# Fifty more filler products of TensorE in twelve waits of a four-layer transformer kernel

## The chip, the cores and the metric

One Trainium2 chip; the kernel runs on all eight of its cores, two dies of four cores each (cores 0 to 3 and 4 to 7). Each core computes one of the eight sequences, and no core waits for another. The metric is the time of the slowest core on the device, in microseconds (us). Each core has TensorE (PE in the profile, its weight loads PEld), VectorE (DVE), ScalarE (ACT), GpSimd (POOL) and SyncE (SP), which run their own lists of instructions and meet at semaphores. TensorE's clock is granted at one of two levels, 1.2 or 2.4 GHz; the profile gives it as a share of full speed, 0.50 or 1.00.

## The reference

x is 8 x 512 x 128. Four layers follow one another, each with adaptive layer norms and gates from a conditioning vector:

```python
h = _layernorm(x, axis=-1) * (1 + ca) + sa
x = x + ga * attention(h)
h = _layernorm(x, axis=-1) * (1 + cb) + sb
x = x + gb * feed_forward(h)
```

The attentions are a linear attention (layer 0), a recurrent one with data-dependent decay (layer 1), a causal softmax attention with 16 heads of width 8 (layer 2) and a full softmax attention with 8 heads of width 16 (layer 3). The feed-forward parts are an expert choice with 16 experts to a group (layer 0), the best two of eight experts with SiLU (layer 1), the best two of eight low-rank adapters on a dense SiLU network (layer 2), and a selective block (layer 3): a router weighs all 512 tokens, the 64 best are ranked, gathered, normed, sent through a small causal attention and a GELU network, and put back. For the two parts that the change touches outside the attentions:

```python
# layer 1: best two of eight experts
scores = jax.nn.softmax(xf @ gate_w, axis=-1)
top_scores, top_idx = jax.lax.top_k(scores, 2)
scale = zeros.at[rows, top_idx].set(top_scores)
# layer 3: ranking
weights = (x @ router_w)[..., 0] + router_b[0]
topv, topi = jax.lax.top_k(weights, 64)
sel_idx = jnp.sort(topi[:, :63], axis=1)
x_sel = x[bidx, sel_idx]
hn = rmsnorm(x_sel, ln1)
```

## The kernel before

A core holds its sequence as 128 channels by 512 tokens. The program is written by hand, engine by engine: `first_pe` and `second_pe` (and their like for the other engines) call the parts in the order of the layers, and all waits are semaphores. Every weight is loaded early or during earlier parts.

Filler products. `warm(key)` (L387) and `fill(bank, n)` (L394) issue matmuls of two tiles of zeros, 128 x 128 by 128 x 256 in bf16, into a bank of PSUM that nobody reads at the time; `warm` takes the number from the table `WARM` and the bank from `place["bank"]` (in the profile's rows L392 is the matmul of `warm`, L396 that of `fill`). They signal no semaphore. Each `warm(key)` stands just ahead of a wait of TensorE. 406 of `warm`'s run in the kernel before.

Layer 1's experts, `f1_pe` (L1105): after the first four products with weights (`up`, L1107 and L1108) comes `warm("f1 2")`, for which the table has no entry, and a wait for the scales that VectorE makes in small steps (`top2` and L1182 to L1193); then L1137 transposes them.

The attentions, `att_pe` (L1351) with `att_act` and `att_dve`: the scores of a pair of heads are computed twice, first as queries by keys (L1438) only to find the maximum of each query, on VectorE (L1550 in the causal one, L1553 in the full one), then, seven steps later (`LAG`), as keys by queries (L1392) with the maximum inside, which ScalarE turns into exponentials (L1483); the products with the values follow (L1410). A step n covers a quarter of the queries of one pair of heads. `warm(f"att{width} {n} scores {e}")` stands ahead of the wait for VectorE's maximum of the step before. Every fourth step VectorE splits the maxima (L1562, L1568) and TensorE turns them (L1421) into the bank `X_BANK`. From step `LAG` on `place["bank"]` is None, so `warm` does nothing. At half of the steps the bank of the values' products is copied out (L1468 on ScalarE) and used anew, with one step without a product; this is step 25 in the causal attention. L1542 is VectorE's first K stack at the start of an attention, L1574 its product with the denominators at the end.

The ranking, `f3_pe` (L1849) with `f3_dve`: VectorE makes each token's weight (L1996, L1999), the table of later ties (L2004) and four tables of comparisons (L2009, L2010); TensorE sums them in columns (L1863 and, once for each table j, L1868) into the ranks; VectorE turns the ranks into one-hot rows (L2012). TensorE gathers the tokens (L1876), transposes the one-hot rows (L1879) and sums the columns of the mask (L1885), while VectorE copies the tokens out (L2016), norms them with two small steps on ScalarE (up to L2025), and TensorE transposes the normed rows (L1893). `warm("f3 eq")`, `warm(f"f3 beaten {j}")` and `warm("f3 1")` stand ahead of the waits for the ties, the tables and the one-hot rows.

Of the kernel before, what the change touches and what calls it, by code (L numbers as in the profile page):

```python
# [207 lines left out]
for _sem, _names in SHARED.items():  # L208
# [18 lines left out]
}  # L227


def build(nc, d, out):  # L230
    with ExitStack() as ctx:
# [5 lines left out]
        def sem(name):  # L237
            name = PLACE.get(name, (name,))[0]
            if name not in sems:
                sems[name] = ctx.enter_context(nc.semaphore(name))  # L240
            return sems[name]
# [37 lines left out]
        f1 = f12[:, 0:NES * EW].rearrange("p (n f) -> p n f", f=EW)  # L279
# [107 lines left out]
        def warm(key):  # L387

            if place["bank"] is None:
                return  # L390
            for _ in range(WARM.get(key, 0)):
                nc.tensor.matmul(ps[place["bank"]][:, 0:256], zerosb[:], zerosb_wide[:], start=True, stop=True)  # L392

        def fill(bank, n):  # L394
            for _ in range(n):
                nc.tensor.matmul(ps[bank][:, 0:256], zerosb[:], zerosb_wide[:], start=True, stop=True)  # L396
# [862 lines left out]
        nmax, nrest = [small2[:, 0:8], small2[:, 8:16]], small2[:, 16:24]  # L1259
        spread_o = wide2[0:64, 0:2].rearrange("p a b -> p (a b)")  # L1260
        LAG, PV_LAG, RING = 7, 2, 4
        S_BANK, X_BANK, PV_BANK = (4, 5), 6, 7
        FIRST_BANKS = ((0, 1), (2, 5))

# [21 lines left out]
        def units_of(width):  # L1286

            return width // 8
# [62 lines left out]
        def att_pe(pe, width, a, value_copy):  # L1351
# [23 lines left out]
            for n in range(steps + LAG + PV_LAG + 1):  # L1375
# [38 lines left out]
                if m is not None:  # L1414

                    warm(f"att{width} {n} maximum")
                    pe.wait_ge(sem("att_pm"), pb + m + 1)
                    if m == 0:
                        pe.wait_ge(sem("att_stA"), 3 * a + 2 * BUILT[width] - units_of(width))
                    for t in range(NT):  # L1420
                        i = nc.tensor.matmul(ps[X_BANK][:, 128 * t:128 * t + 128], max_part[:, m % 2, t, :], identb[:], start=True, stop=True)  # L1421
                    i.then_inc(sem("att_m"), 1)
# [153 lines left out]
        def a2_pe(pe):  # L1576
            att_pe(pe, 8, 0, "a2_vc")
            warm("a2 1")
            pe.wait_ge(sem("att_norm"), at("att_norm", 1))
            nc.tensor.matmul(ps[2][:], wout2[:], oT[:], start=True, stop=True).then_inc(sem("a2_out"), 1)  # L1580
# [197 lines left out]
        def a3_pe(pe):  # L1778
            nc.tensor.matmul(ps[7][:], onesb[0:96, :], bias_parts[:, 384:512].rearrange("p (o n) -> p o n", o=1).broadcast_to([96, NT, 128]),
                             start=True, stop=False, skip_group_check=True)  # L1780
            first_stacks_pe(pe, 16, 1, 0)
            place["bank"] = 6
            warm("a3 0")
            pe.wait_ge(sem("ln_h2"), at("ln_h2", 6))
            for t in range(NT):
                i = nc.tensor.matmul(ps[7][:, 128 * t:128 * t + 128], h3[:, 128 * t:128 * t + 128], wv3[:], start=False, stop=(t == NT - 1),
                                     skip_group_check=True)
            i.then_inc(sem("a3_v"), 1)
            att_pe(pe, 16, 1, "a3_vc")
            warm("a3 1")  # L1790
            pe.wait_ge(sem("att_norm"), at("att_norm", 2))

            for r in range(8):
                i = nc.tensor.matmul(ps[3 + r // 4][0:64, 128 * (r % 4):128 * (r % 4) + 128],
                                     oT[:].rearrange("p (a r) -> p r a", r=8)[:, r, :], ident, start=True, stop=True)
            i.then_inc(sem("a3_ot"), 1)
            warm("a3 2")
            pe.wait_ge(sem("a3_soA"), at("a3_soA"))
            pe.wait_ge(sem("a3_soD"), at("a3_soD"))
            for hd in range(H3N):  # L1800
                i = nc.tensor.matmul(ps[5][:, 64 * hd:64 * hd + 64], spread_o[:, 128 * hd:128 * hd + 128], ident[0:64, 0:64], start=True, stop=True)
            i.then_inc(sem("a3_out"), 1)
# [25 lines left out]
        beaten = wide2[:, 4:6].rearrange("p a b -> p (a b)").bitcast(BF16).rearrange("p (n t) -> p n t", t=T)  # L1828
# [638 lines left out]
```

## Time and profile before

| | |
|---|---|
| median of 3 runs (340.72 to 342.45) | 341.14 us |
| the profiled execution | 340.89 us |
| its span on the slowest core (core 3) | 339.2 us |
| spans of the eight cores | 333.9 to 339.2 us |
| PE busy | 309.4 us (91%) |
| DVE busy | 197.9 us (58%) |
| ACT busy | 150.6 us (44%) |
| POOL busy | 37.4 us (11%) |
| filler products (L392) | 406, 56.7 us busy |

The profile is of one execution, with rows for every core; where no core is named it is the slowest, core 3. The time of an execution is the span from the first to the last instruction of the slowest core and the 1.7 us around it. A busy TensorE says little here, as the filler products count as busy; what counts is which wait ends last, and how long the same work takes on cores that were granted another clock.

### The profile page before, as it was taken

The page shows a single profiled execution, that of the slowest core. Times are in us where ns is not written, and L with a number is a line of the kernel's source. Part 1 is how long each engine was busy: PE and PEld are TensorE (multiplying, and loading weights), DVE is VectorE, ACT ScalarE, POOL GpSimd, SP SyncE. Part 2 cuts the span into 40 slices and gives each one's busy share as a digit, 9 for nine tenths or more (in the row PEclk, how much of TensorE's full clock was granted, in tenths as well). Part 3 has the DMA queues.
Part 4 walks back from the last instruction along what each step waited for, and adds up shares of the span by engine and source line. Part 5 has one row for each costly group of instructions (what it writes and reads, how often), then busy time and mean ns, then how long its engine had stood idle before and what let it go on. Part 6 is the DMA issues. An engine that isn't in the chain of part 4 may idle for free.

```text
span 339.2 us, 5821 instructions; the slowest of 8 cores (333.9 to 339.2 us)
## 1 busy us (share of the span) xinstructions
PE 309.4 (91%) x2308; PEld 175.2 (52%) x2308; DVE 197.9 (58%) x533; ACT 150.6 (44%) x259; POOL 37.4 (11%) x82
## 2 busy tenths in 40 slices
PE   7799999999898988989889999999998999978996
PEld 4577588558773453333224643446533222867774
DVE  1636745377566768687681367752679650354863
ACT  2233152437344562666676224223645687231141
POOL 5500001300000007132232000000040000000000
PEclk9789998999999999899799999999999999997999
DMA  6998009400044015600000300000242000000000
GB/s 163 318 320 230 3 8 252 160 38 4 4 130 171 1 42 150 181 2 1 0 3 2 124 0 1 0 2 0 81 155 77 0 0 3 0 0 3 0 2 31
DMA packets 14366, 22.56 MB, mean 67 GB/s; under 512 B 3799, under 2 KB 11961, under 8 KB 13626
## 3 DMA queue, kind: packets, MB, share of 16 engines
q1 hardware_dynamic: 14048, 22.04, 21.7%
q8 instruction: 18, 0.29, 0.3%
q10 hardware_dynamic: 290, 0.14, 0.2%
q14 instruction: 10, 0.08, 0.1%
HBM read 18.77 MB, written 4.46 MB: 68 GB/s over the span
## 4 chain that ended last, share of the span: by engine, by line
PE 69%; DVE 19%; ACT 6%; issue 3%; DMA 1%; DVEq 0%; ACTq 0%
PE banks L1410 10%; PE banks L392 8%; PE banks L1438 5%; PE banks L412 3%; PE banks L1392 3%; DVE banks L1550 3%; PE banks L416 3%; PE banks L1632 2%; PE banks L1633 2%; DVE small L1553 2%; DMA const<-in_const 1%; PE banks L588 1%; PE banks L1421 1%; PE banks L1118 1%; PE banks L562 1%
## 5 line engine op out<-in xcount | busy, mean ns | idle before, releaser
L392 PE MATMUL banks<-zerosb_wide,zerosb 128*128 128x256 bf16 x406 | 56.7, 280 | 1.3 <-POOL zerosb_wide L2382 1.3
L392 PEld LDWEIGHTS banks<-zerosb_wide,zerosb 128*128 128x128 bf16 x406 | 39.4, 101 | 15.1 <-issue 6.0
L1483 ACT ACTIVATE wide<-banks 128x1024 f32<-128x1024 f32 (+3 forms) x48 | 38.6, 811 | 14.8 <-PE banks L1392 13.5
L1410 PE MATMUL banks<-wide 128*64 128x512 f32 (+3 forms) x192 | 41.4, 520 | 0.0
L1550 DVE CUSTOM_DVE_ANT_0 banks<-banks,const 128x128 f32<-128x128 f32 (+3 forms) x64 | 30.3, 514 | 10.5 <-PE banks L1438 10.2
L1438 PE MATMUL banks<-tiles 128*128 128x512 bf16 (+4 forms) x96 | 26.4, 339 | 6.6 <-DVE small L1550 3.8
L1438 PEld LDWEIGHTS banks<-tiles 64*128 64x128 bf16 (+1 forms) x96 | 7.6, 94 | 31.5 <-DVE small L1550 12.4
L1553 DVE TENSOR_REDUCE small<-banks 128x1 f32<-128x512 f32 x32 | 20.4, 685 | 5.5 <-PE banks L1438 5.3
L1392 PE MATMUL banks<-tiles 128*128 128x512 bf16 (+4 forms) x96 | 21.7, 333 | 0.8 <-ACT tiles L1494 0.7
L426 ACT ACTIVATE sq<-banks 128x256 f32<-128x256 f32 x18 | 6.9, 384 | 31.9 <-PE banks L412 31.5
L1410 PEld LDWEIGHTS banks<-wide 128*64 128x64 f32 x192 | 10.2, 138 | 15.3 <-issue 12.9
L1516 POOL TENSOR_SCALAR_AFFINE_SELECT wide<-wide 128x256 f32<-128x256 f32 x32 | 13.0, 406 | 35.9 <-ACT wide L1483 35.9
L439 DVE TENSOR_TENSOR sq<-banks,rstd 128x256 f32<-128x256 f32 x14 | 5.3, 419 | 15.4 <-ACT rstd L432 15.4
L1536 DVE COPY sq<-banks 32x512 f32<-32x512 f32 x4 | 2.8, 690 | 18.3 <-PE banks L1410 18.3
L1505 POOL TENSOR_TENSOR wide<-state,const 128x1024 f32<-128x1024 f32 x2 | 4.8, 2388 | 65.5 <-ACT state L1244 65.5
L1493 ACT ACTIVATE tiles<-banks 2x512 bf16<-2x512 f32 x12 | 7.1, 588 | 10.1 <-PE banks L1421 10.1
L416 PE MATMUL banks<-sq,const 128*128 128x256 f32 x36 | 11.3, 444 | 0.1
L412 PE MATMUL banks<-X,const 128*128 128x256 f32 x28 | 9.6, 476 | 1.4 <-DMA const<-in_const 1.2
L1392 PEld LDWEIGHTS banks<-tiles 64*128 64x128 bf16 (+1 forms) x96 | 5.9, 95 | 9.5 <-issue 3.2
L1717 ACT ACTIVATE wide<-banks 128x512 f32<-128x512 f32 x8 | 4.8, 597 | 12.2 <-PE banks L1633 12.2
L429 ACT ACTIVATE rstd<-banks,const 128x256 f32<-128x256 f32 x18 | 8.2, 474 | 3.8 <-PE banks L416 3.8
L1505 POOL TENSOR_TENSOR wide<-h,const 128x512 f32<-128x512 f32 x2 | 2.6, 1281 | 62.9 <-ACT h L1811 62.9
(477 smaller groups left out, 563.6 us busy)
## 6 DMA issues: line engine op xcount, KB each, us to landing
tiles<-image SPq DMA_DIRECT2D x20, 128.0 KB, 3.1
f<-in_L_ffn_f SPq DMA_DIRECT2D x1, 2048.0 KB, 15.9
f<-in_f_down SPq DMA_DIRECT2D x1, 2048.0 KB, 20.9
turned<-in_f_turned SPq DMA_DIRECT2D x1, 1728.0 KB, 8.6
wide<-in_wmod SPq DMA_DIRECT2D x1, 1152.0 KB, 9.7
f<-in_stack_const SPq DMA_DIRECT2D x1, 1152.0 KB, 10.8
wide<-in_mask SPq DMA_DIRECT2D x1, 1024.0 KB, 5.2
image<-tiles SPq DMA_DIRECT2D x4, 192.0 KB, 3.1
```

The costliest lines, as they stand in the source:

```text
L392: nc.tensor.matmul(ps[place["bank"]][:, 0:256], zerosb[:], zerosb_wide[:], start=True, stop=True)
L412: nc.tensor.matmul(b[v], k("center"), src[:, half_of(v)], start=True, stop=True).then_inc(sem(f"ln_mean{th}"), 1)
L416: nc.tensor.matmul(b[2 + v], mean_m, s[:, half_of(v)], start=True, stop=True).then_inc(sem(f"ln_var{th}"), 1)
L429: nc.scalar.activation(r[:, half_of(v)], b[2 + v], ACT.Ln, bias=k("eps")[:, 0:1]).then_inc(sem(f"ln_log{th}"), 1)
L1392: i = nc.tensor.matmul(banks[:, t_banks(t).start + half, o:T], k_stack[s][r, 128 * j:128 * j + 128], q_stack[s][r, o:T], start=True, stop= ...
L1410: i = nc.tensor.matmul(ps[PV_BANK][64 * half:64 * half + 64, o:T], values[:, c:c + 64], exps[:, ring(v).start + half, o:T], start=v % (ste ...
L1438: nc.tensor.matmul(ps[S_BANK[half]][:, 0:L], q_stack[s][r, 128 * i:128 * i + 128], k_stack[s][r, 0:L], start=True, stop=True, tile_positio ...
L1483: nc.scalar.activation(exps[:, ring(t), o:T], banks[:, t_banks(t), o:T], ACT.Exp).then_inc(sem("att_exp"), 1)
L1505: nc.gpsimd.tensor_tensor(spread_v[:, :, par, :, 32 * par:32 * par + 32], v_now, by_head, ALU.mult).then_inc(sem(made), 1)
L1516: nc.gpsimd.affine_select(exps[:, ring(t), o:o + 128], exps[:, ring(t), o:o + 128], [[0, 2], [1, 128]], ALU.is_ge, 0.0, base=0, channel_mu ...
L1550: nc.vector.tensor_tensor_reduce(ps[S_BANK[half]][:, 0:L], ps[S_BANK[half]][:, 0:L], k("causal")[:, T - L:T], 1.0, -3.0e38, ALU.add, ALU.m ...
L1553: nc.vector.tensor_reduce(top, ps[S_BANK[half]], AX.X, ALU.max).then_inc(sem("att_max"), 1)
```

## The change

It adds entries to `WARM`, raises two, and adds a table `FILLS` with a call of `fill` ahead of the wait for the split maxima, at steps 25 and 33 of the causal attention. In all 50 products more: 11 ahead of the scales of layer 1's experts, 8 in step 4 of the causal attention and 4 in step 4 of the full one, 4 each at steps 25 and 33, 8 more ahead of the ties of the ranking, 2 ahead of each of its four tables, and 3 more ahead of its one-hot rows.

```diff
-    "a3 1": 21, "a3 2": 7, "ln2.4 mean 0": 6, "ln2.4 square 0": 2, "f3 0": 19, "f3 eq": 6, "f3 1": 3, "f3 4": 10, "f3 6": 3, "f3 7 0": 10,
+    "a3 1": 21, "a3 2": 7, "ln2.4 mean 0": 6, "ln2.4 square 0": 2, "f3 0": 19, "f3 eq": 14, "f3 1": 6, "f3 4": 10, "f3 6": 3, "f3 7 0": 10,
     "f3 7 1": 11, "f3 9": 5, "f3 10": 4, "f3 11": 14, "f3 12": 5, "f3 13": 5, "f3 14": 5,
+    "f3 beaten 0": 2,
+    "f3 beaten 1": 2,
+    "f3 beaten 2": 2,
+    "f3 beaten 3": 2,
+    "f1 2": 11,
+    "att8 4 scores 0": 6,
+    "att8 4 scores 1": 2,
+    "att16 4 scores 0": 4,
 }
...
         LAG, PV_LAG, RING = 7, 2, 4
+        FILLS = {(8, 25): 4, (8, 33): 4}
         S_BANK, X_BANK, PV_BANK = (4, 5), 6, 7
...
                     warm(f"att{width} {n} maximum")
+                    fill(X_BANK, FILLS.get((width, n), 0))
                     pe.wait_ge(sem("att_pm"), pb + m + 1)
```

## Rows read from the trace of the kernel before

**Rows 1.** Cores: us from first to last instruction, mean granted clock.

```profile
core 5: 333.9 us, clock 0.995
core 6: 337.6 us, clock 0.980
```

**Rows 2.** Windows, core 3: stretch, us; PE, PEld, DVE, ACT, POOL busy; granted clock; DMA.

```profile
134.80:138.20 3.40, 3.39 (x18) 1.50 (x16) 1.70 (x10) 1.18 (x2) 0.00 (x0) 0.51 0.60 146
165.50:169.00 3.50, 3.50 (x13) 0.72 (x12) 1.80 (x7) 1.84 (x4) 0.41 (x1) 0.51 0.00 0
308.90:312.30 3.40, 3.40 (x18) 3.40 (x18) 1.01 (x6) 0.98 (x3) 0.00 (x0) 0.50 0.00 0
```

**Rows 3.** Windows, core 6, in the causal attention and around the ranking.

```profile
163.80:167.20 3.40, 3.40 (x14) 0.72 (x13) 1.54 (x7) 1.62 (x4) 0.42 (x2) 0.50 0.00 0
303.70:310.50 6.80, 5.75 (x39) 4.93 (x38) 3.12 (x13) 0.86 (x3) 0.00 (x0) 0.50 0.01 2
```

**Rows 4.** Timeline, core 3: start us, us, engine, line, operation, count [idle before <-releaser].

```profile
128.56 0.75 DVE L1542 TENSOR_SCALAR tiles<-banks,const 128x512 bf16<-128x512 f32 x1 [0.64 <-PE banks L1347]
...
163.76 0.59 ACT L1468 ACTIVATE sq<-banks 128x512 f32<-128x512 f32 x1
...
186.89 0.69 DVE L1574 TENSOR_TENSOR sq<-sq,rstd 128x512 f32<-128x512 f32 x1 [0.56 <-ACT rstd L1497]
```

**Rows 5.** Timeline, core 5: the same three instructions.

```profile
126.23 0.75 DVE L1542 TENSOR_SCALAR tiles<-banks,const 128x512 bf16<-128x512 f32 x1 [0.64 <-PE banks L1347]
...
160.36 0.59 ACT L1468 ACTIVATE sq<-banks 128x512 f32<-128x512 f32 x1
...
181.69 0.69 DVE L1574 TENSOR_TENSOR sq<-sq,rstd 128x512 f32<-128x512 f32 x1 [0.56 <-ACT rstd L1497]
```

**Rows 6.** Chain of waits that ended last, core 3: start us, us, engine, line, count.

```profile
158.55 1.01 PE banks L1410 x4
...
165.69 1.91 PE banks L1410 x4
```

**Rows 7.** Timeline, core 3, TensorE in and after the ranking.

```profile
302.80 0.82 PE L392 MATMUL banks<-zerosb_wide,zerosb 128*128 128x256 bf16 x6
305.38 0.25 PE L1863 MATMUL banks<-minusb,wide 128*128 128x1 bf16 x4 [1.77 <-DVE wide L2004]
...
306.30 0.25 PE L1868 MATMUL banks<-onesb,wide 128*128 128x1 bf16 x4 [0.27 <-DVE wide L2010]
...
308.38 1.72 PE L1876 MATMUL banks<-wide,tiles 128*128 128x137 f32 x8 [0.43 <-DVE tiles L2012]
...
313.29 0.27 PE L1893 MATMUL banks<-const,tiles 128*128 128x128 f32 x1
313.40 1.06 PE L1885 MATMUL banks<-tiles,wide 128*128 128x128 f32 x8
```

**Rows 8.** Timeline, core 3, TensorE behind the waits in the experts and attentions.

```profile
106.82 0.39 PE L1137 MATMUL banks<-identb,tiles 128*24 128x128 bf16 x4 [1.58 <-DVE tiles L1189]
...
133.77 0.21 PE L1438 MATMUL banks<-tiles 64*128 64x128 bf16 x1 [0.88 <-DVE small L1550]
134.32 0.23 PE L1438 MATMUL banks<-tiles 64*128 64x128 bf16 x1 [0.35 <-DVE small L1550]
...
164.85 0.40 PE L1421 MATMUL banks<-identb,max_part 128*128 128x128 bf16 x4 [0.50 <-DVE max_part L1562]
...
178.12 0.40 PE L1421 MATMUL banks<-identb,max_part 128*128 128x128 bf16 x4 [0.84 <-DVE max_part L1562]
...
254.81 0.90 PE L1438 MATMUL banks<-tiles 128*128 128x512 bf16 x2 [0.61 <-DVE small L1553]
```

**Rows 9.** Timeline, core 3, VectorE's copy of the gathered tokens and its norm.

```profile
310.21 0.29 DVE L2016 COPY tiles<-banks 128x128 f32<-128x128 f32 x1 [1.88 <-PE banks L1876]
...
312.00 0.29 DVE L2025 TENSOR_SCALAR tiles<-tiles,small 128x128 f32<-128x128 f32 x1 [1.02 <-ACT small L1964]
```

**Rows 10.** Windows, core 1, after step 4 of the causal attention.

```profile
138.60:142.00 3.40, 3.40 (x16) 0.77 (x12) 1.55 (x9) 1.76 (x4) 0.41 (x1) 0.50 0.91 200
```

## The prediction

> **What bounds the kernel now.** The profiled execution took 340.89 us: 339.2 us of span on the slowest core, core 3, and 1.7 us around it. The median of the three runs is 341.14 us, 0.25 us above it, so I sum against 340.89 and add 0.25 at the end. A difference under about 0.5% (1.7 us) can't be told from no change here.
>
> I read the view of the cores first. All eight run the same program on data of the same shapes, and yet core 5 needs 333.9 us and core 6 337.6 us, at granted clocks of 0.995 and 0.980 [rows 1]. The spread goes with the clock, so the next view is that of windows: on core 3 TensorE is granted 0.50 to 0.51 (1.2 GHz in place of 2.4) in three stretches of some 3.4 us that lie behind places the change edits: in the first steps of the causal attention, at its bank change and in the one-hot products after the ranking [rows 2]. Core 6 has the second of them, and a low stretch of 6.8 us around the ranking [rows 3].
>
> What such a stretch costs is read from the start of the same instruction on core 3 and on core 5, which has full clock through both attentions [rows 4, 5]. The first K stack of the causal attention (L1542) starts 128.56 - 126.23 = 2.33 us later on core 3. The copy of the first half's output (L1468) starts 163.76 - 160.36 = 3.40 us later: the first low stretch cost 1.07 us. The last product with the denominators (L1574) starts 186.89 - 181.69 = 5.20 us later: the second cost 1.80 us. The chain of waits shows why: it runs through TensorE there, and four value products of one shape (L1410) take 1.01 us at full clock and 1.91 us at half [rows 6]. So in these stretches the clock, not a wait, sets the end.
>
> Ahead of each fall TensorE had stood in waits for VectorE. In the ranking it waits 1.77 us for the ties (L1863), then 0.27 us for each table of comparisons (L1868, three rows alike) [rows 7]; in step 4 of the causal attention 0.88 us and 0.35 us for the reductions, and ahead of the maximum that starts at 164.85 us (step 25) 0.50 us [rows 8].
>
> **The price of one added product.** Six of them (L392) took 0.82 us at full clock, the last one's 0.27 us tail included: about 0.11 us apiece [rows 7]. At half clock I take 0.21 us, by the ratio 1.91/1.01 [rows 6].
>
> **Part by part, at full clock.** No semaphore, DMA or wait is added or moved; nothing is passed on the queues of SP or GpSimd. The cost is what does not fit in the idle time in front of the same wait:
> - "f1 2": 11 x 0.11 = 1.2 us in the 1.58 us ahead of L1137. Covered by VectorE's chain of small operations; without that cover 1.2 us.
> - Step 4 of the causal attention: 6 x 0.11 = 0.66 us in 0.88 us, and 2 x 0.11 = 0.22 us in 0.35 us. Covered by VectorE's reductions (L1550).
> - FILLS at steps 25 and 33: 4 x 0.11 = 0.44 us in 0.50 us and in 0.84 us. Covered by the splitting of the maxima (L1562). The first is tight: 0.06 us is left.
> - Step 4 of the second attention: 0.44 us in 0.61 us, covered by the reductions (L1553).
> - "f3 eq": 8 more, 0.88 us in 1.77 us. "f3 beaten": 2 each, 0.22 us in 0.27 us; ahead of the first table the wait is shorter than that, but only the last of the four groups is waited for, and each group regains 0.05 us.
> - "f3 1": 3 more, 0.33 us in the 0.43 us ahead of L1876.
>
> So 50 products, 5.5 us of them, cost nothing on the path as long as the clock is full [rows 7, 8]. No row shows an added product inside these waits: the cost lies between nothing and 0.1 us at each of the two tight places (step 25 and the first table). I take nothing, as the waits that end last are longer in every case.
>
> **What comes back.** If the products keep the clock full, core 3 gets back 1.07 us and 1.80 us in the causal attention. The ranking needs another sum, as no core is at full clock throughout it. On core 3 the first gather (L1876) starts at 308.38 us and the transpose of the normed rows (L1893) at 313.29 us, 4.91 us later. Two things lead to L1893. One is TensorE's own queue: 8 + 4 + 16 float32 products; eight alike at full clock took 1.06 us, (1.06 - 0.27) / 7 = 0.11 us apiece, so 28 take 3.2 us. The other is the gather, then VectorE's copy and norm: the gather's 1.72 us shrinks to 8 x 0.11 + 0.16 = 1.05 us, the copy follows 0.11 us later, and from the start of L2016 to the end of L2025 it is 312.00 + 0.29 - 310.21 = 2.08 us, together 3.25 us [rows 7, 9]. So L1893 comes at about +3.3 us: 1.6 us are saved. I take 1.5 us, since the clock may still be low for a part; the bounds are 0 and 1.6. What is late next is the same chain from L1893 on, already at full clock on core 3, which moves as a whole.
>
> "f1 2" and step 4 of the second attention get nothing back on core 3: it was at full clock there. They are insurance, bounded below by 0 and above by what one low stretch cost elsewhere, 1.07 to 1.8 us; I take 0.
>
> Sum: 340.89 - 1.07 - 1.80 - 1.5 = 336.5 us. The other cores must follow, since the slowest counts. Core 6 is next with 337.6 + 1.7 = 339.3 us; it has the second stretch and both halves of the ranking's [rows 3], so it gets back at least 1.8 + 1.5 us, and its 334.3 us of span stay under core 3's 339.2 - 4.4 = 334.8 us. With the 0.25 us to the median: 336.8 us. The low stretches before 100 us are touched by no edit, and where they fall differs from core to core, so another core may be the latest by a few tenths: I forecast 337.0 us.
>
> **Rivals.**
> - *One stretch stays.* Core 1 falls to 0.50 from 138.6 to 142.0 us [rows 10], after the steps that step 4's products can reach. For it: no edit lies between step 4 and step 25. If a core that is late already gets such a stretch, 1.07 us come back on it, or, with the ranking's kept, 1.5 us: 337.0 + 1.1 to 1.5 = about 338.3 us.
> - *The products don't hold the clock.* Core 5 runs the same code with the same waits at full clock through both attentions, so these waits alone don't decide it, and products of zeros may not either. Against it: the three falls lie behind waits that hold few such products or none [rows 2, 7, 8]. Then all three stretches stay, and all products lie in waits: 341.1 us. The Trainium skill (TensorE: Matmul & The Clock Gate, Why this matters for your kernels) warns of idle gaps between bursts that are longer than any here; by that rule gaps like these would be harmless, nothing would be gained, and the time would be this rival's. The trace disagrees with it: the clock fell behind waits of 0.88 us and 0.50 us [rows 2, 8].
> - *The products meet a half clock (slower).* If the clock has fallen before the first product of a wait, each takes 0.21 us. In step 4 that is 1.26 us against 0.88 and 0.42 against 0.35: 0.45 us late. At step 25 it is 0.84 against 0.50: 0.34 us. In the ranking 14 take 2.9 us from 302.80 us, so the ties end 0.3 us late or more; each group then takes 0.25 + 0.42 us where VectorE delivers a table every 0.52 us, four times 0.15 us; and six ahead of L1876 take 1.26 us where 0.9 us are there: 1.3 us in all. Together 2.1 us on top of what is lost now: 343.2 us [rows 7, 8]. It decides from the point where the fall comes ahead of the products rather than behind them.
>
> **How the numbers follow.** All three stretches gone: 337.0 us (335.8 to 338.0), chance 0.62. One stays: 338.3 us (to 339.4), 0.23. No hold: 341.1 us, 0.10. Half clock: 343.2 us, 0.05. The range leaves out the last two and takes in the first two with their bounds: 335.7 to 339.5 us. Faster by over 0.5% (under 339.4 us) is the first two, 0.85; within 0.5% the third, 0.10; slower 0.05.
>
> **What would show it.** Right: the view of windows gives 1.00 on all cores at 130 to 138, 163 to 169 and 300 to 312 us; the idle times ahead of L1863, L1438 (step 4), L1421 (step 25) and L1137 shrink by 0.11 us per product while the waits end at the same place; L1893 starts 3.3 us after L1876; L1542 to L1574 takes 55.5 us on every core, as on core 5. Wrong: a granted 0.50 in one of these stretches on the slowest core, or L1876, L1421 or L1137 starting late behind L392 products with no wait in front.

## The result and the profile after

The kernel after takes 337.23 us (median of four runs, 336.88 to 337.88), the kernel before 341.14 us; the ratio is 0.9879, with a 95% interval of 0.9842 to 0.9916. The forecast was 337.0 us (335.7 to 339.5). Medians and ratios leave out executions in which all or half of a die's cores ran at a lower clock throughout, which befall every kernel here.

The profiled execution after took 337.23 us, with a span of 335.5 us on core 4. Line numbers of the kernel after stand 8 higher than before in the helpers and the first two layers, 9 or 10 higher from the attentions on (L1410 is L1419, L1542 L1552, L1468 L1478, L1574 L1584, L1876 L1886, L1893 L1903; the matmul of `warm` is L400, that of `fill` L404). The view of the cores after answers to [rows 1]:

```profile
core 0: 335.3 us, clock 0.989
core 2: 332.8 us, clock 0.993
core 3: 334.5 us, clock 0.985
core 4: 335.5 us, clock 0.980
core 5: 331.5 us, clock 1.000
core 6: 334.2 us, clock 0.983
```

Core 3 went from 339.2 to 334.5 us and core 6 from 337.6 to 334.2 us. Core 4 is the latest now, 1.0 us behind core 3.

The view of windows on core 4 (columns as in [rows 2]) has the edited stretches: step 4 and what follows, the bank change, the ranking and the one-hot products, and as the last row a stage that no edit touches:

```profile
134.80:138.20 3.40, 3.25 (x23) 1.51 (x22) 2.76 (x13) 1.89 (x3) 0.00 (x0) 1.00 0.78 180
163.30:166.70 3.40, 3.40 (x23) 1.03 (x21) 2.55 (x13) 2.73 (x5) 0.81 (x2) 1.00 0.00 0
301.00:304.40 3.40, 2.41 (x33) 1.16 (x31) 3.05 (x12) 0.00 (x0) 0.00 (x0) 1.00 0.00 0
304.40:311.20 6.80, 6.70 (x54) 5.91 (x53) 3.81 (x13) 1.47 (x4) 0.00 (x0) 1.00 0.00 1
323.30:326.70 3.40, 3.40 (x18) 2.53 (x17) 0.88 (x4) 1.45 (x4) 0.00 (x0) 0.50 0.00 0
```

Apart from the last row the granted clock is 1.00 where [rows 2, 3] had 0.50. The timeline of core 4 has the three instructions of [rows 4, 5], and the four value products that follow the bank change:

```profile
128.16 0.75 DVE L1552 TENSOR_SCALAR tiles<-banks,const 128x512 bf16<-128x512 f32 x1 [0.64 <-PE banks L1356]
...
162.29 0.59 ACT L1478 ACTIVATE sq<-banks 128x512 f32<-128x512 f32 x1
...
164.16 1.08 PE L1419 MATMUL banks<-wide 128*64 128x512 f32 x4
...
183.65 0.69 DVE L1584 TENSOR_TENSOR sq<-sq,rstd 128x512 f32<-128x512 f32 x1 [0.56 <-ACT rstd L1507]
```

The four value products take 1.08 us, where core 3 took 1.91 us before [rows 6]. From L1552 to L1584 it is 55.49 us, as on core 5 before (55.46 us [rows 5]); core 3 took 58.33 us [rows 4]. Now the timeline of TensorE on core 4 around the ranking, to be laid beside [rows 7]:

```profile
302.12 0.25 PE L1873 MATMUL banks<-minusb,wide 128*128 128x1 bf16 x4 [0.89 <-DVE wide L2014]
...
304.21 0.82 PE L400 MATMUL banks<-zerosb_wide,zerosb 128*128 128x256 bf16 x6
305.12 1.21 PE L1886 MATMUL banks<-wide,tiles 128*128 128x137 f32 x8
306.17 0.60 PE L1889 MATMUL banks<-const,tiles 128*128 128x128 f32 x4
306.61 1.95 PE L1895 MATMUL banks<-tiles,wide 128*128 128x128 f32 x16
308.56 0.33 PE L1903 MATMUL banks<-const,tiles 128*128 128x128 f32 x1
```

The wait ahead of L1873 fell from 1.77 to 0.89 us [rows 7]: eight products at 0.11 us apiece. From the first gather to the transpose it is 3.44 us in place of 4.91.

The same instructions start on all cores, so the kernel can be cut into stages whose length doesn't depend on when they begin. The table has the difference between two starts in the timeline of each core, in us:

| stage (lines after) | before, cores 0 to 7 | after, cores 0 to 7 |
|---|---|---|
| L1552 to L1478 | 34.12 35.48 35.20 35.20 36.55 34.13 34.14 34.12 | 34.15 34.13 35.51 34.13 34.13 34.13 34.13 34.12 |
| L1478 to L1584 | 22.90 21.34 22.89 23.13 21.33 21.34 22.88 23.12 | 21.35 21.35 21.35 21.35 21.35 21.34 21.35 21.35 |
| L1886 to L1903 | 5.21 5.22 5.21 4.91 5.22 4.92 5.20 4.91 | 4.27 3.44 3.44 3.44 3.44 3.44 3.44 3.44 |
| L666 to L700 (first experts) | 15.20 13.80 13.77 15.00 13.83 13.73 15.28 15.21 | 15.17 15.06 13.79 14.91 16.31 13.79 16.31 14.91 |

The last row is a stage without an edit. It has a low stretch on some cores in either kernel, and core 4 has a double one there after.

Core 3's own balance: 35.20 - 34.13 = 1.07, 23.13 - 21.35 = 1.78 and 4.91 - 3.44 = 1.47 us, together 4.32 of the 4.7 us. The rest is the start, 0.4 us shorter in this execution.

Two stretches are left in the edited stages. In the view of windows, core 2 has one behind step 8 of the causal attention and core 0 one at the one-hot rows:

```profile
136.85:140.25 3.40, 3.40 (x16) 0.77 (x12) 1.50 (x9) 1.81 (x4) 0.41 (x1) 0.50 0.69 168
```

```profile
303.95:307.30 3.35, 3.35 (x20) 3.04 (x17) 0.73 (x2) 0.00 (x0) 0.00 (x0) 0.50 0.00 0
```

On core 0 the clock fell at 303.9 us, just as the six products in front of L1886 began. The timeline of its TensorE shows them at 1.44 us in place of 0.82, and L1886 right behind, 0.3 us late:

```profile
303.77 0.25 PE L1878 MATMUL banks<-onesb,wide 128*128 128x1 bf16 x4
303.89 1.44 PE L400 MATMUL banks<-zerosb_wide,zerosb 128*128 128x256 bf16 x6
305.12 2.04 PE L1886 MATMUL banks<-wide,tiles 128*128 128x137 f32 x8
```

### The profile page after: what moved, and what is told of

Its sections match the earlier page's. It is cut to its first block, busy times and chain, and to the rows that moved or that the text cites. A ratio compares the mean times of both kernels' runs of the same rounds, so it can differ in the third digit from the quotient of the medians.

```text
span 335.5 us, 5921 instructions; the slowest of 8 cores (331.5 to 335.5 us)
## 1 busy us (share of the span) xinstructions
PE 312.9 (93%) x2358; PEld 179.1 (53%) x2358; DVE 197.4 (59%) x533; ACT 150.4 (45%) x259; POOL 37.2 (11%) x82
## 4 chain that ended last, share of the span: by engine, by line
PE 72%; DVE 17%; ACT 6%; issue 3%; DMA 1%; DVEq 0%; ACTq 0%
PE banks L1419 10%; PE banks L400 10%; PE banks L1448 5%; PE banks L420 3%; PE banks L1401 3%; PE banks L424 3%; DVE banks L1560 2%; PE banks L1642 2%; PE banks L1643 2%; DVE small L1563 2%; PE banks L404 1%; PE banks L612 1%; DMA const<-in_const 1%; PE banks L596 1%; PE banks L1126 1%
## 5 line engine op out<-in xcount | busy, mean ns | idle before, releaser
L400 PE MATMUL banks<-zerosb_wide,zerosb 128*128 128x256 bf16 x448 | 63.7, 283 | 2.2 <-POOL zerosb_wide L2392 1.3
L400 PEld LDWEIGHTS banks<-zerosb_wide,zerosb 128*128 128x128 bf16 x448 | 43.7, 103 | 17.8 <-issue 7.6
L1419 PE MATMUL banks<-wide 128*64 128x512 f32 (+3 forms) x192 | 40.2, 508 | 0.0
L1419 PEld LDWEIGHTS banks<-wide 128*64 128x64 f32 x192 | 10.0, 135 | 14.9 <-issue 12.6
```

The source lines that it names most:

```text
L1419: i = nc.tensor.matmul(ps[PV_BANK][64 * half:64 * half + 64, o:T], values[:, c:c + 64], exps[:, ring(v).start + half, o:T], start=v % (ste ...
```

## The experiments

The theory: the added products keep the clock full over the three stages, and what comes back is what each low stretch cost. The rivals: one part carries it all, a stretch that is kept full falls later, or it is enough that TensorE isn't idle.

Ratios are to runs of the kernel before that were made alongside, with medians of 340.85 to 341.83 us. Stages are named by the lines of the kernel after. The edits are shown against the kernel after, unless the text names another, and cut: of a line of the table only the entries that change stand, and `...` stands for lines left out.

**The ranking's products alone.**

```diff
-    "f1 2": 11,
-    "att8 4 scores 0": 6,
-    "att8 4 scores 1": 2,
-    "att16 4 scores 0": 4,
...
-        FILLS = {(8, 25): 4, (8, 33): 4}
+        FILLS = {}
```

> Only the 19 products of the ranking are added (f3 eq 14, two for each table, f3 1 six). Theory (the products keep the clock full behind the ranking, and what comes back is the one-hot products' share alone): from the first gather (L1886 in the kernel after) to the transpose of the normed rows (L1903) 3.44 us on every core in place of 4.91 to 5.22, the two stretches of 0.50 in the causal attention stay (L1478 to L1584 at 22.9 to 23.1 us on several cores, as in the kernel before), 339.4 us, 1.5 to 1.8 us under the kernel before. Rival (the attention's products alone carry the gain, the ranking's wait ends at the same place in any case): 4.9 us or more between L1886 and L1903, and no difference from the kernel before.

Measured: 340.15 us, ratio to the kernel before 0.9945 (0.9915 to 0.9975), 1.7 us under the 341.83 us that the kernel before took alongside. L1886 to L1903 is 3.44 us on all eight cores. The attention's stretches are there as before: L1478 to L1584 takes 22.90 to 23.11 us on four cores, L1552 to L1478 35.19 to 36.56 on five. The windows of core 0 show the one stage low and the other full:

```profile
163.95:167.30 3.35, 3.35 (x12) 0.60 (x12) 1.69 (x8) 1.72 (x4) 0.41 (x1) 0.50 0.00 0
305.00:308.40 3.40, 3.23 (x32) 2.62 (x32) 1.65 (x7) 0.00 (x0) 0.00 (x0) 1.00 0.00 0
```

**The causal attention's products alone.**

```diff
-    "f3 eq": 14, "f3 1": 6
+    "f3 eq": 6, "f3 1": 3
...
-    "f3 beaten 0": 2,
...
-    "f1 2": 11,
...
-    "att16 4 scores 0": 4,
```

> Only the 16 products of the causal attention are added (step 4 and the two bank changes). Theory: L1478 to L1584 takes 21.35 us on all cores, L1552 to L1478 34.1 us on at least six, and the ranking's low stretches stay with 4.9 to 5.2 us between its first gather and its transpose; 338.6 us, 2.0 to 2.9 us under the kernel before. Rival (a stretch that is kept full here falls somewhere later, so that the part alone gives nothing): 21.35 us there, but the time of the kernel before, with more low stretches behind 190 us than it had.

Measured: 339.35 us, ratio 0.9923 (0.9883 to 0.9963). L1478 to L1584 is 21.34 to 21.36 us on all cores, L1552 to L1478 34.14 or 34.15 us on seven and 35.47 on one. The ranking keeps 4.45 to 4.91 us, less than expected: every core has a single low stretch of 3.4 us there, where five had 6.8 us before. Core 6's windows are the mirror of the ones above:

```profile
163.20:166.60 3.40, 3.40 (x24) 0.94 (x21) 2.38 (x11) 2.76 (x5) 0.94 (x3) 1.00 0.00 0
303.70:307.10 3.40, 3.25 (x17) 2.71 (x18) 0.70 (x2) 0.00 (x0) 0.00 (x0) 0.50 0.00 0
```

So the parts stand by themselves: 0.55% and 0.77%, together 1.32%, against 1.21% for the whole change, within the intervals. Neither part pushes its stretch into a later stage. They aren't wholly independent, as the attention's products alone already shorten the ranking's low stretch on some cores; why wasn't tried. One core fell in a place that had been full on all cores before, at 108.86 us behind layer 1's scales; the next run is about that.

**Without the insurance.**

```diff
-    "f1 2": 11,
...
-    "att16 4 scores 0": 4,
```

> The kernel after without the 11 products ahead of the scales of layer 1's experts and the 4 in step 4 of the full attention. Theory (these two places had full clock before and gain nothing): 337.2 us, within 0.3% of the kernel after, and full clock at 106 to 112 us and at 250 to 258 us on every core. Rival (they hold stretches that would fall on one core or another): a stretch of 0.50 behind one of the two places on some core, and 1 to 1.8 us more on it.

Measured: 337.88 us in one execution, 0.65 us above the median after, which is too few to tell the whole apart. The stage can be told: on core 4 the clock fell at 108.5 us, and from the transposes of the scales (L1145) to L1552 that core took 23.07 us where the other seven took 21.74. Its TensorE in the timeline, and its window:

```profile
106.67 0.39 PE L1143 MATMUL banks<-identb,tiles 128*24 128x128 bf16 x4 [1.58 <-DVE tiles L1195]
...
109.68 2.10 PE L398 MATMUL banks<-zerosb_wide,zerosb 128*128 128x256 bf16 x9
```

```profile
108.50:111.85 3.35, 3.35 (x15) 1.94 (x14) 2.98 (x5) 2.57 (x5) 0.00 (x0) 0.50 0.01 2
```

Nine filler products that take 1.16 us on core 4 of the kernel after took 2.10 here. The 11 products of `"f1 2"` are missing in four other kernels: in the kernel before and with the ranking's products alone no core fell there, with the attention's alone one of eight, with the one-column products of the next run two. That is 4 cores of 40 in the profiled executions without the 11, and none of 64 in the eight with them. They are worth 1.33 us on a core that does. In the full attention no core fell with or without its four products.

**The same idle times filled with one column.**

```diff
+        def thin(bank, n):
+            for _ in range(n):
+                nc.tensor.matmul(ps[bank][:, 0:1], zerosb[:], zerosb_wide[:, 0:1], start=True, stop=True)
...
+            thin(place["bank"], 4 * THIN.get(key, 0))
...
-                    fill(X_BANK, FILLS.get((width, n), 0))
+                    thin(X_BANK, 4 * FILLS.get((width, n), 0))
```

The edit is against the kernel before; `THIN` holds the numbers that the change adds to the table.

> Each of the 50 added products is replaced by four of one column (128 x 1 in place of 128 x 256). Four of that shape take about 0.11 us by the row of L1873, as much as one product of 256 columns, so the idle times are filled as long as in the kernel after. Rival (it is enough that TensorE isn't idle): 337.2 us, with full clock at 163 to 169 and at 303 to 311 us on nearly all cores, as after. Theory (the products of the kernel after count for what they stream): the stretches of the kernel before at 0.50 come back at 163 to 169 and 302 to 311 us on most cores, L1478 to L1584 at 22.9 us or more and L1886 to L1903 at 4.9 us or more there; 341 us, the time of the kernel before.

Measured: 341.90 us, ratio 0.9997 (0.9974 to 1.002): no gain at all against the 341.83 us of the kernel before alongside. On core 6 the idle time ahead of the ties is 0.97 us, nearly as short as with the wide products (0.89 us on core 4), and yet the stretches are back in its windows:

```profile
302.76 0.94 PE L399 MATMUL banks<-zerosb_wide,zerosb 128*128 128x1 bf16 x32
...
305.35 0.25 PE L1872 MATMUL banks<-minusb,wide 128*128 128x1 bf16 x4 [0.97 <-DVE wide L2013]
```

```profile
141.90:145.30 3.40, 3.40 (x16) 0.77 (x12) 1.41 (x9) 1.83 (x4) 0.41 (x1) 0.50 0.57 155
305.75:312.50 6.75, 6.61 (x76) 6.03 (x75) 2.96 (x13) 0.98 (x3) 0.00 (x0) 0.50 0.00 0
```

That TensorE isn't idle is not enough: products of one column, with a whole load of weights each, did not hold the clock where those of 256 columns did. L1886 to L1903 is 4.91 to 5.27 us on all cores. In the causal attention the falls came earlier than expected: seven cores have two low stretches at 132 to 146 us (L1552 to L1478 36.6 to 36.7 us, which one core had before), and the stretch at the bank change came back on one core only (L1478 to L1584 23.12 us), where the theory had it on most.

**The price of a product that is not covered.**

```diff
-    "f3 1": 6
+    "f3 1": 16
```

> The kernel after with 16 products ahead of the one-hot rows (L1886) in place of 6. It measures the price of products that the wait no longer covers. Theory (0.11 us apiece at full clock): the 6 fill all but some 0.1 us of the wait, so 10 more make L1886 start 1.0 us later on every core; from the tables' last product to L1886 2.0 to 2.1 us in place of 1.04, and 1.0 us more in all, 338.2 us. Rival (TensorE has slack behind L1886, its later waits take the delay up): L1886 later by 1.0 us, but the transpose of the normed rows (L1903) at the same place as after and the time unchanged.

Measured: 338.13 us in one execution. On core 4, at full clock, sixteen products take 1.91 us, and from the last table's products to L1886 it is 1.86 us in place of 1.02: 0.84 us later for ten products of 0.11 us, since 0.25 us of the wait had been left. L1886 to L1903 is 3.36 us, 0.08 us less, and everything behind it keeps its length on seven cores, so about 0.75 us are lost for good: TensorE has no slack behind L1886. On core 5 the clock had fallen ahead of them, and the timeline gives the price at half clock, (3.52 - 0.2) / 16 = 0.21 us apiece with the tail of the last left out:

```profile
301.93 3.52 PE L400 MATMUL banks<-zerosb_wide,zerosb 128*128 128x256 bf16 x16
```

That is 1.6 us more than the 1.91 us at full clock, for the same sixteen.

**Wider products in the first experts.** Six cores of the kernel after fall at 53 to 60 us. On core 4 it is a stretch of 6.8 us, and ahead of it TensorE hadn't waited since 49 us. Window and timeline after:

```profile
53.65:60.45 6.80, 6.80 (x27) 5.26 (x27) 3.21 (x4) 1.87 (x5) 2.30 (x10) 0.50 0.99 263
```

```profile
49.02 1.95 PE L604 MATMUL banks<-const,wide 128*128 128x128 f32 x16 [0.45 <-DVE wide L666]
50.80 4.29 PE L612 MATMUL banks<-tiles 128*128 128x32 f32 x32
54.91 1.47 PE L400 MATMUL banks<-zerosb_wide,zerosb 128*128 128x256 bf16 x6
```

```diff
-                i = nc.tensor.matmul(ps[2][:, 32 * n:32 * n + 32], inter_tok[:, n, :], permBD[:, 32 * n:32 * n + 32],
-                                     start=True, stop=True)
+                i = nc.tensor.matmul(ps[2][:, 32 * n:min(32 * n + 128, T)], inter_tok[:, n, :], permBD[:, 32 * n:min(32 * n + 128, T)],
+                                     start=True, stop=True, skip_group_check=True)
```

> The kernel after, with the 16 products of the first layer's experts (L612) moving 128 columns in place of 32; the columns too many are written over by the next product. Six cores of the kernel after fall to 0.50 at 53 to 60 us, right behind these products, though TensorE was busy without a gap there. Theory (the same cause as in the edited stages): the product keeps its 0.11 us, as the 128 x 128 float32 products of L604 take 0.11 us each, the stretches at 53 to 60 us go on all cores, from VectorE's L666 to TensorE's L700 13.8 us on every core in place of 14.9 to 16.3 on six of them, and the time is 1.1 to 1.5 us under the kernel after: 335.9 us. Rival (wider products take longer): L612 over 3.7 us at full clock, and the time up to 1 us above the kernel after. Second rival (the fall there has another cause): L612 as long as before, the stretches stay, 337.2 us.

Measured: 335.72 us (335.57 to 335.94), ratio to the kernel before 0.9844 (0.9821 to 0.9868). The trace has 32 of these products, not 16. L666 to L700 is 13.72 to 13.81 us on all eight cores. The products keep their time and the stretch behind them is at 1.00; timeline and windows of core 4:

```profile
50.56 3.66 PE L612 MATMUL banks<-tiles 128*128 128x128 f32 x32
```

```profile
51.00:54.40 3.40, 3.40 (x34) 3.37 (x33) 0.59 (x2) 0.00 (x0) 0.61 (x2) 1.00 0.94 217
54.40:61.20 6.80, 6.57 (x40) 4.14 (x38) 5.95 (x10) 3.85 (x8) 3.54 (x11) 1.00 0.91 279
```

The weight loads fill these 3.4 us (3.37 us of PEld), so the columns that are added cost nothing.

**Everything that is left.** The edit comes on top of the wider experts.

```diff
-    "f3 eq": 14
+    "f3 eq": 20
...
+        EARLY = {(8, 8, 0): 2, (8, 8, 1): 3}
...
+                            fill(X_BANK, EARLY.get((width, n, e), 0))
...
-                                     value_pairs[:, pair].rearrange("p e d -> p (e d)"), start=True, stop=True)
+                                     u[10][:, 16 * pair:128], start=True, stop=True, skip_group_check=True)
...
-                    i = nc.tensor.matmul(ps[3][:, 6 * l + j:6 * l + j + 1], wmod[:, l, 128 * j:128 * j + 128], silu_c[:, l:l + 1], start=True, stop=True)
+                    i = nc.tensor.matmul(ps[3][:, 6 * l + j:6 * l + j + 64], wmod[:, l, 128 * j:128 * j + 128],
+                                         silu_c[:, l:l + 1].broadcast_to([128, 64]), start=True, stop=True, skip_group_check=True)
```

> The kernel after with L612 at 128 columns, the modulations' products (L2300, one column) at 64 columns of the same vector, the values' products of the selective block (L1941) at up to 128 columns, 20 products in place of 14 ahead of the ties, and 2 and 3 filler products ahead of the scores at step 8 of the causal attention, where 0.26 and 0.35 us are left. Theory (what is left of low clock in the kernel after can be kept full in the same way): TensorE's first product with the running state (L488) starts at 18.4 to 18.8 us on every core (two cores of the kernel after did, the others 19.3 to 20.6), L666 to L700 13.8 us, L1552 to L1478 34.1, L1478 to L1584 21.35, L1886 to L1903 3.44 us on every core, no 0.50 between 20 and 330 us; spans of 331 to 332 us and 333.3 us in all, under both kernels. Rival (the low stretches move to the next weak place): the number of low stretches per core stays, 336 to 337 us. Second rival (the wider products lengthen the stages that they lie in): L2300 or L1941 over 0.11 us apiece at full clock, and 337 us or more.

Measured: 335.05 us (three executions, 334.75 to 335.83), ratio 0.9835 (0.9798 to 0.9873). No core had a 0.50 between 15 and 328 us in the profiled execution, but that is more than the time shows: the gain on the kernel with the wide experts alone is 335.72 - 335.05 = 0.7 us, where 333.3 us had been expected. Three things took from it in the profiled execution (334.75 us). The time is 2.65 us longer than the span of its slowest core (332.1 us), in place of the 1.7 us of the kernel before; in the executions behind the medians of this kernel and the next it is 1.98 to 2.93 us in seven of eight, behind all other medians here at most 1.85, and why stays open. Cores 1 and 2 ended 1.3 us later behind L1903 (27.2 in place of 25.9 us), since the last store took 2.1 us on them and 0.8 us on core 4. And two cores lost 0.4 and 0.7 us at step 8. On core 5 the stacks of that step came late, and the new products stood behind the wait for them:

```profile
135.05 0.39 PE L404 MATMUL banks<-zerosb_wide,zerosb 128*128 128x256 bf16 x2 [0.65 <-DMA tiles<-image]
135.37 0.23 PE L1450 MATMUL banks<-tiles 64*128 64x128 bf16 x1
135.53 0.50 PE L404 MATMUL banks<-zerosb_wide,zerosb 128*128 128x256 bf16 x3
```

In the other two executions granted clocks down to 0.988 on single cores tell of low stretches as well.

**The same, with the products of step 8 ahead of that wait; and the modulations alone.** The edit is against the kernel before this one; the modulations alone stand on the kernel after.

```diff
-        EARLY = {(8, 8, 0): 2, (8, 8, 1): 3}
+        EARLY = {(8, 8, "pair"): 3, (8, 8, 1): 1}
...
+                        fill(X_BANK, EARLY.get((width, n, "pair"), 0))
                         pairs_loaded(pe, width, p)
```

> The kernel with all the wider products, with another place for the filler products at step 8 of the causal attention: 3 ahead of the wait for the third pair's stacks, which come by DMA, and 1 ahead of the second score, in place of 2 and 3 behind that wait. On two of eight cores of the kernel before this one the stacks came late, TensorE stood 0.65 us for them on one (core 5), and the products came on top of that: L1552 to L1478 took 34.88 and 34.56 us in place of 34.16. Theory: ahead of that wait they are covered, L1552 to L1478 34.13 to 34.3 us on every core and clock 1.00 there, 334.9 us. Rival (the late stacks alone cost this, not the products behind them): 34.5 us or more again on the cores where TensorE waits for the stacks.

> The kernel after with only the modulations' products (L2300) at 64 columns of the same vector in place of one. Theory (the low stretches at 11 to 18 us come from the stretch of one-column products ahead of them): TensorE's first product with the running state (L488) starts at 17.4 to 18.7 us on every core, no 0.50 between 11 and 18 us, and L666 to L700 as in the kernel after, with low stretches at 53 to 60 us; about 336.5 us. Rival (the start varies with the first loads and the clock there follows them): 19.3 us or more on some cores again, and a 0.50 at 11 to 18 us there.

Measured: 335.65 us, ratio 0.9827 (0.9796 to 0.9858), and 336.60 us for the modulations alone in one execution. Step 8 is at 34.13 to 34.15 us on all cores, but no core waited for the stacks in that execution, so it isn't shown that the new place hides a late one. The theory on the start fell: three and five cores fell again at 11 to 14 us, and L488 started as late as 20.6 and 21.4 us. The timeline of core 0 in the first of the two has the clock at 1.00 from 4.7 us, then a long wait of TensorE, and a fall at 11.5 us in the midst of it:

```profile
8.50 1.04 PE L400 MATMUL banks<-zerosb_wide,zerosb 128*128 128x256 bf16 x8
12.33 1.19 PE L474 MATMUL banks<-hp,wq 128*128 128x512 f32 x1 [2.79 <-DVE hp L452]
```

**More products at the start, twice.** The edit is against the last kernel with all the wider products.

```diff
-    "a0 0": 8
+    "a0 0": 16
```

> The last kernel with all the wider products, with 16 filler products in place of 8 ahead of the first layer's queries (L474 in the kernel after). Behind its wider modulations' products some cores still fell to 0.50 at 11 to 18 us, and on them TensorE had stood up to 2.79 us in this wait; cores that hadn't risen to 1.00 yet stood 0.72 us. Theory (the falls at the start come from this wait): no core falls between its first rise and 20 us, and TensorE's first product with the running state (L488) starts at 19.9 us at the latest; 334.5 us, at most 0.5 us under the last kernel. The price: at half clock 8 more take 1.7 us, 1 us more than the wait of such a core leaves. Rival (slower): these cores set the end, L488 starts at 20.6 us or later on them, and the time is that of the last kernel or above, 335.5 to 336.5 us.

> The last kernel once more, unchanged, since its first look gave two values only (334.25 and 333.79 us). Theory (the products at the start and the wider products keep what they gave): 333.8 to 334.5 us, 2.0 to 2.3% under the kernel before, at most one core with a 0.50 between 11 and 18 us. Rival (the first look was a lucky draw of the first loads): 335 to 336 us, as the kernel with 8 products there.

Measured: 334.25 and 333.79 us in the first run, and 333.06 us (332.58 to 334.51) in the second, ratio to the kernel before 0.9776 (0.9750 to 0.9803). In the first, one core of eight still fell (core 2, at 14.4 us); in the second none did, and L488 starts at 17.5 to 18.5 us on all of them. The view of the cores of the second has them within 1.0 us of each other:

```profile
core 0: 330.6 us, clock 0.999
core 1: 330.3 us, clock 0.998
core 2: 331.3 us, clock 0.999
...
core 5: 330.5 us, clock 0.998
```

This version is 1.0 to 1.2% faster than the kernel after as well (by the two ratios, and by 333.06 against 337.23 us). Of the cores that had risen to 1.00 before the wait at L474, all eight fell in it or behind it in the kernels before and after (waits of 1.56 to 3.24 us), 8 of 21 in the three kernels with the wider modulations and eight products, and 1 of 15 in the two with sixteen. No run has sixteen products without the wider modulations, so their shares stay open.

## Why the prediction was right, and where it was not

**The bound.** That the clock and not a wait set the end in the three stretches is borne out: each part alone gives back its own stages (one core's 35.47 us is the exception) and leaves the other's low stretch standing, though the ranking's became shorter with the attention's products alone, and products that fill the same time without holding the clock give nothing.

**The terms.** Causal attention 1.07 us forecast, 1.07 measured; bank change 1.80 forecast, 1.78 measured; ranking 1.5 taken, 1.47 measured on core 3. Within the ranking one term was mis-sized: L1903 was put at +3.3 us and came at +3.44. The gather and VectorE's norm lead to it, as forecast, but the eight products of 137 columns were taken at 0.11 us each plus a tail, 1.05 us, and took 1.21 us. The taken 1.5 was below the bound of 1.6, and that margin covered it. It had been left for another reason, a clock still low for a part; on core 3 the clock was full there, so this was luck.

**The price of a product.** 0.11 us at full clock and 0.21 at half are what the runs gave (1.91 and 3.52 us for sixteen). At the two tight places the products cost nothing that shows: from the ties' sums to the gather it is 3.00 us on core 4 as on core 3 before (L1873 to L1886, [rows 7]), and at step 25 L1431 comes 0.85 us behind the last score in place of 0.84 (core 4 after, core 6 before). The tail was left out of the groups: ahead of step 33 the wait fell from 0.84 us [rows 8] to 0.30, 0.10 more than four products taken by themselves. The timeline of core 4 after:

```profile
173.97 0.61 PE L404 MATMUL banks<-zerosb_wide,zerosb 128*128 128x256 bf16 x4
...
174.88 0.40 PE L1431 MATMUL banks<-identb,max_part 128*128 128x128 bf16 x4 [0.30 <-DVE max_part L1572]
```

**What the sum ends on.** Core 6 was put at 334.3 us at most and came to 334.2; core 3 at 334.8 and came to 334.5. That another core might be the latest by a few tenths was the 0.2 us on top. It was 1.0 us: core 4. At L1903 cores 3 and 4 were level (308.56 us), as core 4's double low stretch in the first experts (16.31 us against 14.91) was made up by a start 1.1 us shorter and 0.3 us behind the experts; then core 4 alone had a low stretch at 323 us (26.94 us from L1903 to the end, 25.94 on core 3). That the forecast of 337.0 us met 337.23 so closely is in part luck of such draws.

**Steps that missed.** First, "1.00 on all cores" in the edited stages held on six of eight. Core 2 has the rival's own stretch, 1.4 us behind step 8, as core 1 had in [rows 10], and core 0 lost 0.83 us between L1886 and L1903 and 0.3 us ahead of it. Neither core set the end in this execution: core 2 had been early, and core 0 ended 0.2 us ahead of core 4. Of the six profiled executions with step 4's products and none at step 8, four have a core with the stretch behind step 8, and in one of them (the modulations alone) it is the latest core; so the 0.23 for that rival looks fair. Second, the half clock ahead of the products, to which 0.05 went, did happen in the kernel after, on one core and in one group: 1.44 us for six products in place of 0.82, and L1886 late by 0.3 us of the 0.36 worked out (1.26 against 0.9). Third, the insurance was taken at 0. For the profiled execution that was right. For the kernel it wasn't: without its 11 products 4 cores of 40 fell at 108 us, for 1.33 us, inside the bounds of 1.07 and 1.8 that had been given. One execution without a fall doesn't show that a place is safe.

Fourth, the cover of step 4 was read wrongly. The 0.88 us ahead of its first score [rows 8] were put down to VectorE alone, but 0.48 us of TensorE's wait go to ScalarE's stacks (L1463), and the new products stand behind that part. The timeline of core 4 after shows it:

```profile
132.98 0.82 PE L400 MATMUL banks<-zerosb_wide,zerosb 128*128 128x256 bf16 x6 [0.48 <-ACT tiles L1463]
133.73 0.23 PE L1448 MATMUL banks<-tiles 64*128 64x128 bf16 x1
...
134.83 0.40 PE L1431 MATMUL banks<-identb,max_part 128*128 128x128 bf16 x4
```

The first score starts 5.57 us behind L1552 in place of 5.21 on core 3 before [rows 4, 8], so the six products do not fit and make it 0.36 us late. Nothing of it reaches the end: L1431 starts 6.67 us behind L1552, as on core 5 before. The same holds in step 4 of the full attention, where the first score comes 0.21 us late and the second does not. That these products were free is owed to slack that the prediction had not counted.

**Idle gaps.** The clock fell behind waits of 0.3 to 1.8 us, and on core 4 at 53.65 us behind no wait at all. So the rival by the rule on idle gaps of the Trainium skill (TensorE: Matmul & The Clock Gate, Why this matters for your kernels) is out. Another section of that page of the Trainium skill (A second HAM failure mode: psum-queue depth-cycling) tells of a kernel in which short idle times between groups of matmuls let the clock go back and forth; the edited stages agree with it as far as the waits ahead of each fall go [rows 7, 8]. The one-column run and the stage at 53 us do not: in the first the idle times were nearly filled and the clock fell all the same, and in the second TensorE's rows have no idle time.

Open: behind L1903 the rest takes 0.06 us longer on nearly every core of the kernels with the ranking's products (17.46 in place of 17.40 us from L1903 to L1952); L1903 itself takes 0.33 in place of 0.27 us there, and why wasn't tried.

## What to carry to other kernels

Where cores with the same program differ in time, cut the program into stages by the starts of the same instructions on each core: a stage that has two lengths, one at each level of the clock, gives the price of a low stretch and the gain from filling it, and the stages add up. Fill up to the wait that covers the products and not beyond (0.11 us apiece is lost then, 0.21 at half clock), look for the other waits of the same step first, as products behind one of them start late (0.48 us in step 4), and insure places that happen to be full in the one profile at hand. Where weight loads set the pace, try a wider moving operand: in the first experts it cost nothing (3.66 us either way) and took the low stretch away as filler products do elsewhere.

## What the runs showed that was not expected

- The clock fell with TensorE busy throughout: 32 matmuls of 32 columns, 3.66 us at full clock, no wait since 49 us, then 0.50 for 3.4 or 6.8 us on six of eight cores. With 128 columns it is the same 3.66 us, and 1.00 there on all cores of the five profiled executions.
- Thirty-two products of one column take 0.94 us and eight of 256 columns 1.04 us; the first gave no gain (ratio 0.9997), the second the whole.
- A low stretch has a repeatable price for its place: 1.33 us behind layer 1's scales, 1.07 to 1.4 in the first steps of the causal attention (2.4 to 2.6 for two), 1.54 to 1.78 at the bank change, 1.0 at 323 us (L1903 to the end).
- At the start one wait (L474 for VectorE's L452) was 0 to 3.2 us long from core to core in the kernel after. With wider modulations and eight more products ahead of it one core of sixteen fell to 0.50 there after it had risen, where three of eight did in the kernel before and five in the kernel after.
- The six products in step 4 made the score behind them 0.36 us late, and the time lost nothing by it.
